# Writing out a two-pass hardware loop over batches in a fused adaLN, MLA attention and ternary FFN kernel

### Which function is being tuned?

```python
mod = (silu(c) @ wmod).reshape(B, 6, 1, -1)
sa, ca, ga, sb, cb, gb = (mod[:, i] for i in range(6))
ga = (2 * (ga >= 0) - 1) * maximum(abs(ga), 0.25)       # gb likewise
h = layernorm(x) * (1 + ca) + sa
q = rmsnorm(h @ wq_a.T, q_a_ln_w) @ wq_b.T              # 32 heads x (64 plain + 64 rotary)
ckv, k_pe = split(h @ wkv_a.T, [32])
k_nope, v = split_heads(rmsnorm(ckv, kv_a_ln_w) @ wkv_b.T)
scores = (rope(q) @ rope(k).T) * softmax_scale, causal
x = x + ga * ((softmax(scores) @ v) @ wo.T)
h = layernorm(x) * (1 + cb) + sb
gate, up = h @ ternary(w_gate).T, h @ ternary(w_up).T   # ternary(w) = round(clip(w / (mean|w| + eps), -1, 1)) * mean|w|
x = x + gb * ((gate * up) @ ternary(w_down).T)
```

### What was edited?

The loop over batches 1 and 2 becomes a Python loop, which runs while the program is built. Each engine's stream then holds the body twice, with `b` a number, so that every count that a wait names is a constant. The instructions of a batch, their order and their buffers stay as they are.

```diff
     def batches(eng, batch):
 
         batch(0, True, True)
-        with eng.Fori(1, B - 1) as b:
+        for b in range(1, B - 1):
             batch(b, True, False)
         batch(B - 1, False, False)
```

### What did one profiled run look like?

The page is one execution under the profiler, slowest core; times in us unless marked ns, Lnnn a source line. Parts: engine busy times, 40 slices in busy tenths (PEclk is TensorE's granted clock), DMA queues, the critical chain, the costliest instruction groups (busy, mean ns, idle before and its releaser), DMA issues.

```text
span 1119.1 us, 18636 instructions
## 1 busy us (share of the span) xinstructions
PE 1030.2 (92%) x5904; PEld 684.5 (61%) x5904; DVE 642.2 (57%) x1917; ACT 456.4 (41%) x848; POOL 387.9 (35%) x436
## 2 busy tenths in 40 slices
PE   5659999999999999999999999999999999999897
PEld 3425555556777656564876666564777666664585
DVE  3665666766654666664645556674735666653422
ACT  1444545523322545452421454551431454551421
POOL 2124554611122645530221564630220564640101
PEclk9869999989999999999999999999999999999999
DMA  9683423410022312120021321220021321200000
GB/s 292 242 255 82 133 72 84 133 39 10 1 29 46 88 30 57 31 77 1 11 29 30 86 49 38 50 77 1 10 29 27 78 57 30 58 25 14 11 1 38
DMA packets 32498, 68.58 MB, mean 61 GB/s; under 512 B 4520, under 2 KB 7592, under 8 KB 31312
## 3 DMA queue, kind: packets, MB, share of 16 engines
q1 hardware_dynamic: 30096, 58.45, 21.0%
q10 hardware_dynamic: 2304, 8.91, 2.3%
HBM read 37.71 MB, written 4.21 MB: 37 GB/s over the span
## 4 chain that ended last, share of the span: by engine, by line
PE 47%; issue 14%; POOL 3%; ACT 2%; DMA 2%; DVE 2%; SPq 0%; POOLq 0%; ACTq 0%; DVEq 0%
PE ps L1062 7%; PE ps L875 5%; PE ps L899 5%; PE ps L866 5%; PE ps L900 5%; PE ps L901 5%; PE ps L914 4%; PE ps L1089 4%; PE ps L907 3%; PE ps L962 2%; DMA raw<-st 1%; POOL h_lo L466 1%; ACT pts L734 1%; POOL pts L626 1%; DMA qh<-mrow_sb 1%
## 5 line engine op out<-in xcount | busy, mean ns | idle before, releaser
L1209 DVE CUSTOM_DVE_ANT_0 ps<-ps,mask 128x512 f32<-128x512 f32 (+3 forms) x512 | 236.8, 522 | 128.0 <-PE ps L875 121.5
L734 ACT ACTIVATE pts<-ps 128x512 f32<-128x512 f32 (+2 forms) x384 | 197.0, 524 | 119.7 <-PE ps L901 112.0
L626 POOL TENSOR_SCALAR_AFFINE_SELECT pts<-pts 128x256 f32<-128x256 f32 x256 | 106.6, 433 | 239.9 <-ACT pts L734 239.8
L899 PE MATMUL ps<-qh,k_hi 128*128 128x512 f32 (+2 forms) x384 | 175.3, 456 | 3.1 <-DMA qh<-mrow_sb 1.9
L617 POOL TENSOR_TENSOR ql<-raw,qh 96x1024 fp32r<-96x1024 f32 x64 | 152.6, 2387 | 32.0 <-ACT qh L721 31.8
L900 PE MATMUL ps<-qh,k_lo 96*128 96x512 f32 (+2 forms) x384 | 139.4, 363 | 0.0
L901 PE MATMUL ps<-ql,k_hi 96*128 96x512 f32 (+2 forms) x384 | 138.5, 361 | 0.0
L875 PE MATMUL ps<-k_hi,qh 96*128 96x512 f32 (+3 forms) x512 | 119.6, 337 | 9.7 <-ACT qh L721 7.4
L962 PE MATMUL ps<-g_sb,ut_sb 128*128 128x512 f32 x256 | 112.7, 594 | 2.6 <-DVE ut_sb L1227 2.6
L875 PEld LDWEIGHTS ps<-k_hi,qh 96*128 96x128 f32 x512 | 86.8, 191 | 39.2 <-issue 21.1
L866 PE MATMUL ps<-qnT,wq_sb 128*128 128x512 f32 x192 | 103.7, 630 | 5.8 <-DVE bit L1347 2.6
(11 more groups left out here) (153 smaller groups left out, 1524.5 us busy)
## 6 DMA issues: line engine op xcount, KB each, us to landing
raw<-st SPq DMA_DIRECT2D x96, 256.0 KB, 4.2
wo_g<-wo ACTq DMA_DIRECT2D x8, 1024.0 KB, 4.7
x_sb<-x SPq DMA_DIRECT2D x4, 1024.0 KB, 5.4
stage<-wmod SPq DMA_DIRECT2D x2, 2048.0 KB, 13.9
x_res<-x SPq DMA_DIRECT2D x4, 1024.0 KB, 5.1
out<-ut_sb SPq DMA_DIRECT2D x16, 256.0 KB, 2.0
gate_raw<-wg SPq DMA_DIRECT2D x1, 2752.0 KB, 11.0
up_raw<-wu SPq DMA_DIRECT2D x1, 2752.0 KB, 15.2
```

What stands on the lines that cost most here:

```text
L734: act.activation(p_of(kc, h0, nh), ps_of(kc, nh, i % 3), ACT.Exp, scale=SCALE).then_inc(e_done, 1)
L899: pe.matmul(o, k_hi[:, k], qh[:, h0:h0 + nh, kc * P:], start=True, stop=False)
L1209: dve.tensor_tensor_reduce(ps[:, bank, off:off + n], ps[:, bank, off:off + n], mask[:, S - n:S], 1.0, NEG, ALU.add, ALU.max, mt[:, h * TC ...
```

### What were the times without the change?

| what | value |
|---|---|
| median of three runs | 1118.39 us |
| the profiled execution's own time, and its span | 1120.79 us, 1119.1 us |
| instructions | 18636 |
| PE busy | 1030.2 us, 92% of the span |
| DVE, ACT, POOL busy | 57%, 41%, 35% |
| PE's share of the chain that ended last | 47%, "issue" 14% |
| instruction queues | 51 packets, 0.84 MB, and 47 packets, 0.39 MB |
| PE, last FFN block to the first max matmul after the first head group: batch 0 to 1 | 351.79 to 374.93: 23.14 us |
| the same, batch 1 to 2 | 605.53 to 632.75: 27.22 us |
| the same, batch 2 to 3 | 863.41 to 886.69: 23.28 us |
| granted TensorE clock, 352.0 to 377.4 / 609.8 to 635.2 / 867.6 to 889.0 | 1.00 / 0.93 / 1.00 |

### Did it help?

The kernel needs nearly the same time, 0.42% less.

The changed kernel takes 1114.17 us (median of 16 runs, 1110.78 to 1116.82), beside 1118.66 us for the kernel before on the same chips (16 runs, 1115.33 to 1121.67). The ratio is 0.9958 with a 95% interval of 0.9946 to 0.997. So the change saves 4.5 us, and the interval allows 3.4 to 6.0 us.

What follows compares the result with a forecast made beforehand. PE was taken to bound the kernel, busy 92% of the span. From 1118.39 us, 3.94 for the loop's turn and 0.3 for register arithmetic were subtracted, giving 1114.2 us, range 1112.2 to 1117.0 us.

Steps and rivals of the forecast that it cites:

- The turn is priced by comparing it with the way out of the loop, 3.94 us: Last FFN block to next batch's max matmul on PE: 27.22 us over the turn, 23.28 out of the loop; 3.94 saved.
- The rest is mostly clock: At the turn, beyond the 2.14 us idle gap on PE, the 3.94 us were mostly a granted clock of 0.93.
- The register arithmetic is worth 0.3 us, in the chains of small VectorE operations between attention and FFN: Between attention and FFN, each small DVE step waits for a count; constant counts save 0.3 us, elsewhere hidden behind PE.
- the predicted 4.2 us: Whole kernel: the saving from 1118.39 to 1114.2 us, made of 3.94 us at the turn and 0.3 us of register arithmetic.
- Fetching longer streams adds nothing: Third body in every stream: nothing added for fetching it, since batches 0 and 3 run straight without such a gap.
- the other side: Second copy: fetching stalls PE, two gaps of 3.94 us replace one, about 1122.3 us; slower by over 0.3% had chance 0.04.

### Why was the prediction right, and where its terms were not?

**The main cause.** The saving is mostly the jump back of one engine, TensorE, which needs instructions that it no longer holds. Between two profiles without a fall of the clock it is 2.8 of 3.9 us saved; 1.0 us more comes from waits whose counts were computed in registers. With TensorE's loop alone written out, the stretch of TensorE over the turn (from the last FFN block to the next batch's first sum matmul) fell from 23.71 us, or 22.24 us in a second profile, to 19.79 us, and the kernel took 0.9951 of the time before (0.9935 to 0.9968). With every other engine written out and TensorE's loop kept, the stretch stayed at 21.97 and 21.61 us, with an idle gap of 2.25 and 1.90 us. All written out, it is 19.46 us.

**"The turn is priced by comparing it with the way out of the loop, 3.94 us": right method, term too large.** The same comparison in a second profile of the unchanged kernel gives 22.24 - 19.60 = 2.64 us, of which 2.22 us are the idle gap. The first profile had the same gap (2.14 us) and 1.5 us more, because the granted clock fell to 0.5 behind it, 1.2 GHz. That fall came in one of four profiles with this turn, so counting it in full was the error: one profile was taken for the rule. A fair term is 2.6 us, and 4.1 us when the clock falls.

**"The rest is mostly clock": right for the profile that it was read from.** Between 618 and 620 us of that profile the clock was 0.50 and every matmul of 512 columns took 0.63 us in place of 0.40.

**"The register arithmetic is worth 0.3 us, in the chains of small VectorE operations between attention and FFN": wrong place, and the term too small.** From the last head group's sums to the first FFN matmul both kernels take 30.17 us, so that place gave nothing. The cost lies in waits of the FFN and at the change of batch. With constant counts VectorE starts 0.70 us after ScalarE's end in place of 0.86 us in the last FFN block of a looped batch, and TensorE's wait for it shrinks by the same 0.16 us; earlier in the FFN of such a batch TensorE's wait for VectorE's first `i_lo` (the low part of the gate and up product) shrinks from 1.36 to 1.20 us and a later wait for VectorE from 0.38 to 0.20 us. Between the second profile of the unchanged kernel and that of the changed one, the two stretches from last FFN block to first sum matmul at the ways into and out of the loop fell by 0.12 and 0.16 us, and the rest of the two looped batches by 0.40 and 0.31 us: 1.0 us together. The comparison of one head group in the loop with one written out (18.86 against 18.83 us) could not show this. TensorE is busy 18.21 of the 18.86 us there, and what it loses ahead of its one wait, for GpSimd, shortens that wait (0.62 us with register counts, 0.72 with constants). It says nothing of stretches without such a wait behind them.

**The sum.** From the last FFN block of batch 0 to that of batch 3 those two profiles take 750.84 and 746.91 us, a difference of 3.93 us without any fall of the clock: 2.78 us at the turn (0.17 us of it is again VectorE's wait with a register count), 0.99 us from the arithmetic as above, and 0.16 us in the last batch, which is left unexplained. With a fall at the turn in some executions the mean is somewhat higher, and the measured 4.5 us (3.4 to 6.0) holds that. That the predicted 4.2 us came so close is partly luck: one term was too large by about 1.2 us and the other too small by about 0.7.

**"Fetching longer streams adds nothing": right, and the other side (a stall in the second copy as at the turn, about 1122.3 us) did not come.** The written-out streams, now four batch bodies in place of three, fetched 85 packets of instructions in place of 98. TensorE executed 248 instructions for each packet fetched in the looped kernel and 259 in the written-out one, so the looped body had been fetched in both passes already, and a copy of it costs no more fetching. A jump over a long body fetches about 2 packets more than the instructions executed need (an estimate from the counts: 4 packets for 465 instructions more). That it throws away what was fetched ahead would explain this; it is not shown.

**Why a jump costs 2 us here.** The evidence is an empty loop on TensorE added to the changed kernel between two batches, a jump back over two instructions, which left the stretch there at 19.46 us against 19.44 without it, and five loops of small matmuls put behind the kernel: those of 64, 512 and 1280 instructions a pass turned with no gap, while those of 2048 and 4800 had gaps of 3.71 and 2.97 us. The body here is long: over one batch period of the unchanged kernel (377.4 to 635.2 us) the profile counts 1428 matmuls and 1424 weight loads, so at least 2800 instructions.

The Trainium skill, Runtime: NRT & Kernel Launch, section "Instruction fetch mechanics", says that a taken branch whose target is outside the current window of two pages forces a fetch of the target page before execution goes on, and that TensorE's instruction memory has 128 KiB, 2048 instructions. The gaps agree with such a fetch, and with 2048 instructions as the size held: none at 1280 instructions, gaps from 2048 on. The same section puts the window at two pages of 16 KiB, which would be 512 instructions; for TensorE the loop of 1280 instructions without a gap is against that, and the measurement decides.

The Trainium skill, Advanced Engine Details and Errata, section "Control Flow Timing", gives about 108 ns for a compare-and-branch. The runs here can't show it, since the short jump on TensorE left no idle time.

What stays open is why the clock falls behind some of these gaps and not others (the other engines' loops may make a fall likelier: one of two profiles with them, none of two without), and why the gap was 3.0 to 3.7 us in the loops put behind the kernel and 1.9 to 2.25 us in it.

### What carries over to other kernels?

- Price a hardware loop at its turn, on the engine that sets the time: compare the stretch over the jump back with the same stretch where the loop is entered or left. Here it was 2.6 us a turn, paid once; with many passes of a long body it is paid each time, and for a body of up to 1280 instructions on TensorE it was not paid at all.
- Counts computed in registers cost nothing in the head groups, where a later wait of TensorE took up the loss, and 0.16 us at a wait in the FFN where the next engine stood ready. Look for them at each wait that TensorE is held by, and measure every stretch: the chain that was named ahead of the measurement gave nothing.
- When two single profiles are compared, first subtract the stretches that the change does not touch. Here 4.8 of 10.0 us lay there, mostly in falls of the granted clock (2.7 and 1.6 us), and such falls came and went between executions of the same kernel.

### What did the runs show of the hardware that was not expected?

- A gap of 2.14 to 2.25 us on TensorE was followed by half clock in one of three profiles and cost 1.5 us more there; a fourth, of 1.90 us, was not. Gaps of 3.71 and 2.97 us, in one execution, were both followed by it, at 1.4 and 2.5 us.
- The granted clock in batch 0 was 0.93 from 227 to 276 us and 0.96 from 309 to 357 us in one execution of the unchanged kernel, and 1.00 in the other, and the last FFN block of batch 0 began at 351.79 us in the first and at 347.53 us in the second: 4.3 us, nearly as much as the whole change brought. With TensorE alone written out the clock was 0.93 and 0.96 there too, so it follows neither version.
- Writing out two passes of a loop lowered the instruction traffic, from 98 packets to 85.
